# A graph-network kernel: the one-hot tiles of a group are built one step later, and ScalarE squares from PSUM

## The chip, the cores and the metric

The kernel runs on one core of a Trainium2 chip. The metric is the device time of one execution in microseconds. TensorE is called PE here, VectorE DVE, ScalarE ACT, GpSimd POOL and SyncE SP. The accumulator memory that PE writes is PSUM, the working memory is SBUF.

## What is computed

A stack of four graph networks runs over 12,500 nodes and 412,500 edges. The change touches the third one alone, an edge and node network with two rounds. Its edge part, which takes the time, is this in the reference:

```python
n = _ln(_mlp(node_feat, ...)); e = _ln(_mlp(edge_feat, ...))
for s in range(2):
    ce = concatenate([e, n[senders], n[receivers]], axis=-1)
    e = e + _ln(_mlp(ce, edge_blk_w0[s], edge_blk_b0[s], edge_blk_w1[s], edge_blk_b1[s]), ...)
    agg = segment_sum(e, receivers, num_segments=num_nodes)
    n = n + _ln(_mlp(concatenate([n, agg]), ...), ...)
```

`_mlp` is two matrix products with a SiLU between them, 64 wide; `_ln` is a normalisation over the 64 features, with gain and bias. Everything is float32.

## The kernel before

The program is a row of passes. Edge passes e0 to e5 alternate with node passes. The change touches `sorted_mlp`, which builds e2 (round 0, in the code `enc` is true) and e3 (round 1, `enc` is false). Each is a loop over 110 blocks of 3,750 edges, sorted by target.

A block has 35 cells of 128 edges, cut into five groups by `PARTS5`: four of 8 cells and one of 3. The steps of a group s in block k are these. DVE builds one-hot tiles (`picks`: three `pick` tiles and one `to_hot`, L1877 and L1878) from rows of indices that SP loads. PE multiplies them with a table that lies in SBUF as three bf16 parts, and so gathers node rows into PSUM (`gather`, L2196 to L2201). DVE copies that to SBUF (`gathered_`, L1894). PE transposes it and adds the edge state (`hidden1`); ACT applies SiLU (`act1_`, L2077). PE multiplies by the second matrix (`out1`: a bias matmul at L2229, then L2232). ACT copies the result to `unit1` (L2087) and squares it into `sq1` (L2091). DVE sums the squares (`var1`, L1915). When all five groups of a block are summed, `roots` works out 1/sqrt by 12 small instructions in a chain (from L1971 on). In the next block's round DVE scales the units (`norm1`, L1905) and PE adds them up by target (`sums`, L2243, and at the block's end `carry`, L2249 to L2251); DVE's `merge` (L1946 to L1958) brings the result together. In e2 the first edge network is worked out in the same loop, by like steps with a 0 in the name (`out0`, `var0`, `norm0` at L1885, its PE transposes `first_` and `second_`).

The order on every engine is written out by hand. `body(k)` does three things interleaved: the first network of block k (e2 alone), the gather and second network of block k-1 (`main`), and the scaling and summing of block k-2 (`out_`). PE's body runs steps s = 0 to 7: in step s it does `gather(s)`, `sums(s-1)`, `hidden1(s-2)` and `out1(s-3)`, so steps 5 to 7 hold no gather, and step 7 is `out1(4)` alone. The first six bodies are written out, then a loop takes two bodies per turn.

PSUM is short. In e2 there is one bank each for the gathered rows, for `hidden1` and for `out1` (`NB` = 1); in e3 there are two (`NB` = 2). So in e2 `gather(1)` has to wait until `gathered_(0)` has emptied the bank, and `out1(s)` waits for ACT to have read `out1(s-1)`. Every `picks` has two buffers for its tiles; it waits for the gather of two groups earlier.

SP loads the index rows for block k in two halves; the first (`load_rows`) waits for `picks` of group 1 of block k-1.

Of the kernel before, what the change touches and what calls it, by code (L numbers as in the profile page):

```python
# [107 lines left out]
def _gnn(nc, ctx, ins, out):  # L108
# [1534 lines left out]
    def sorted_mlp(st, name, rnd):  # L1643
# [3 lines left out]
        NG = len(PARTS5)  # L1647
# [81 lines left out]
        def inside(k):  # L1729
            return not isinstance(k, int) or k < BLOCKS  # L1730
# [119 lines left out]
        def vector(dve):  # L1850
# [123 lines left out]
            def body(k, x, before):  # L1974
                y = 1 - x
                new, main, out_ = enc and inside(k), mains(k, before), outs(k, before)
                for s in G_ALL:
                    if main and enc:
                        norm0(k - 1, y, s)
                    if main and s:  # L1980
                        gathered_(k - 1, y, s - 1, before - 1)
                    if main and 1 <= s < NG - 1:
                        picks(k - 1, y, s + 1, before - 1)
                    if out_:
                        norm1(k - 2, x, s)
                    if before >= 3 and s == 0:
                        merge(k - 3, y, before - 3)
                    if out_ and s == 3:
                        shifts(k - 2, x, before - 2)
                    if new and s >= 2:  # L1990
                        var0(k, x, s - 2)
                    if main and s == 4:
                        var1(k - 1, y, 0)
# [8 lines left out]
                if inside(k):  # L2002
                    windows(k, x, before)
                if inside(k):
                    picks(k, x, 0, before)
                    picks(k, x, 1, before)
                if main:
                    var1(k - 1, y, 2)
                    var1(k - 1, y, 3)
                    var1(k - 1, y, 4)  # L2010
# [5 lines left out]
        def scalar(act):  # L2016
# [18 lines left out]
            def out0_(k, x, s, before):  # L2035
# [6 lines left out]
                if s >= 2 or before:  # L2042
                    act.wait_ge(v0.sem, group_at(v0, "", k, s, 2))
                act.wait_ge(ao.sem, ao.at(f"copy{s}", k))
                act.activation(sq0[(x + s) % 2][:, 0:width(s)], unit0(x)[:, c:e, :].rearrange("p c f -> p (c f)"), ACT.Square).then_inc(ao.sem, 1)

# [32 lines left out]
            def out1_(k, x, s, before):  # L2079
# [8 lines left out]
                if s >= 2 or before:  # L2088
                    act.wait_ge(v1.sem, group_at(v1, "", k, s, 2))
                act.wait_ge(aO.sem, aO.at(f"copy{s}", k))  # L2090
                act.activation(sq1[p][:, 0:width(s)], unit1[:, c:e, :].rearrange("p c f -> p (c f)"), ACT.Square).then_inc(aO.sem, 1)  # L2091

# [36 lines left out]
        def tensor(pe):  # L2129
# [23 lines left out]

            def out0(k, x, s, before):
                if s or before:
                    pe.wait_ge(ao.sem, group_at(ao, "copy", k, s, 1))
                pe.matmul(ps_o0[:, 0:turned(s)], ones3[:, :], row3["eenc1"][:, 0:turned(s)], start=True, stop=False)
                pe.wait_ge(ah.sem, ah.at(f"{s}", k))
                for j in pairs(s):
                    mm = pe.matmul(ps_o0[:, j * LANES:(j + 1) * LANES], act0[(x + s) % 2][:, j * LANES:(j + 1) * LANES], W["eenc1"][:, :],  # L2160
                                   start=False, stop=j == pairs(s)[-1])
                mm.then_inc(to.sem, 1)
# [62 lines left out]
            def out1(k, x, s, before):  # L2225
                p = (x + s) % 2
                if s >= NB or before:
                    pe.wait_ge(aO.sem, group_at(aO, "copy", k, s, NB))
                pe.matmul(ps_o1[p % NB][:, 0:turned(s)], ones3[:, :], row3[f"eblk1_{rnd}"][:, 0:turned(s)], start=True, stop=False)  # L2229
                pe.wait_ge(aH.sem, aH.at(f"{s}", k))  # L2230
                for j in pairs(s):
# [1108 lines left out]
```

## Time and profile before

| | us |
|---|---|
| median of 3 runs | 23869.15 |
| lowest and highest | 23852.19, 23884.69 |
| the profiled execution: its time | 23884.69 |
| the profiled execution: its span | 23882.9 |
| PE busy | 18912.0 (79%) |
| DVE busy | 13514.9 (57%) |
| ACT busy | 6289.1 (26%) |
| mean granted PE clock (of full speed) | 0.766 |

The span is the time from the first to the last instruction of the profiled execution; 1.8 us lie around it. In the timelines a start is given in us from the start of the span; the idle time before an instruction stands in brackets with what ended it. "issue" means that the profile shows nothing that the engine waited for. In the 40 slices of the page e2 and e3 are the stretch in which PE is busy for 80 to 99% of the time.

### The profile page before, as it was taken

Reading aid. Unit: us, or ns where it says so; the run is one execution under the profiler, and the core shown is the slowest. Engines: PE = TensorE matmul, PEld = TensorE weight load, DVE = VectorE, ACT = ScalarE, POOL = GpSimd, SP = SyncE. Lnnn points to the kernel's source line nnn. Section 1 sums busy time; section 2 is a strip of 40 time slices with the busy share of each in tenths; the row PEclk is TensorE's granted clock in tenths of the full one; section 3 lists DMA queues with packets and bytes.
Section 4 is the critical chain, followed back from the end, with each engine's and each line's share of the span. In section 5 each row is a group of like instructions: output and inputs, shape, how many; then the busy total and the mean of one; then the engine's idle time right before and its main releaser. Section 6 shows DMA issues by size and latency. Waiting matters only on the chain. (4 is left out here: it accounts for less than half of the span.)

```text
span 23882.9 us, 721115 instructions
## 1 busy us (share of the span) xinstructions
PE 18912.0 (79%) x285234; PEld 16756.7 (70%) x285234; DVE 13514.9 (57%) x33071; ACT 6289.1 (26%) x12086; POOL 5356.2 (22%) x3991
## 2 busy tenths in 40 slices
PE   0666666666669896799999999959999999678787
PEld 0566666566558886688888888847777777578787
DVE  1788888888644444444454445445455455455555
ACT  0111111111112221355455555423333333211111
POOL 0788888888600000000000000000000000001010
PEclk9655555555567776899999999969999999755555
DMA  2222222222222221233333333324444444234344
GB/s 83 48 52 50 53 50 53 50 52 51 45 64 86 86 86 57 87 104 104 105 105 105 104 104 105 104 66 137 133 133 135 133 134 134 80 119 147 116 149 125
DMA packets 1485388, 2229.96 MB, mean 93 GB/s; under 512 B 773860, under 2 KB 961010, under 8 KB 1440840
## 3 DMA queue, kind: packets, MB, share of 16 engines
q1 hardware_dynamic: 1168296, 1839.20, 24.5%
q10 hardware_dynamic: 176604, 300.32, 3.4%
q0 software_dynamic: 139040, 67.50, 2.9%
q8 instruction: 1352, 22.15, 0.4%
q14 instruction: 96, 0.79, 0.0%
HBM read 1651.47 MB, written 551.16 MB: 92 GB/s over the span
## 5 line engine op out<-in xcount | busy, mean ns | idle before, releaser
L751 POOL DMA_INDIRECT records<-e_sort_rec,e_sort_index x3300 | 4456.2, 1350 | 1063.7 <-issue 1051.8
L2196 PE MATMUL e_s_ps_g<-e_s_parts,e_s_pick 128*128 128x64 bf16 x65340 | 2884.5, 199 | 634.2 <-issue 296.6
L2196 PEld LDWEIGHTS e_s_ps_g<-e_s_parts,e_s_pick 128*128 128x128 bf16 x65340 | 2640.2, 102 | 782.4 <-issue 473.2
L2289 POOL DMA_INDIRECT e_s_spill<-send,e_s_lists x220 | 210.4, 956 | 11056.7 <-DVE e_s_g_sb L1898 5658.1
L1894 DVE COPY e_s_g_sb<-e_s_ps_g 128x512 f32<-128x512 f32 x880 | 607.6, 690 | 2795.1 <-PE e_s_ps_h L2219 1398.7
L1318 PE MATMUL e_s_g<-e_s_parts,e_s_pick 128*128 128x16 bf16 x65340 | 1816.8, 174 | 359.2 <-DVE e_s_values L1234 226.6
L1318 PEld LDWEIGHTS e_s_g<-e_s_parts,e_s_pick 128*128 128x128 bf16 x65340 | 1778.5, 104 | 406.5 <-DVE e_s_values L1234 247.5
L2201 PE MATMUL e_s_ps_g<-e_s_window,e_s_to_hot 128*128 128x64 bf16 x23100 | 1966.8, 198 | 3.1 <-issue 2.5
L2243 PE MATMUL e_s_ps_sum<-e_s_unit,e_s_wide 128*128 128x128 f32 (+1 forms) x15400 | 1918.3, 277 | 5.7 <-DVE e_s_merged L1958 5.5
L1075 PE MATMUL e_sort_acc<-e_sort_thirds,e_sort_hot 128*128 128x48 f32 x7260 | 1574.6, 414 | 362.1 <-DVE e_sort_hot L913 362.1
L1075 PEld LDWEIGHTS e_sort_acc<-e_sort_thirds,e_sort_hot 128*128 128x128 f32 x7260 | 1556.9, 332 | 394.5 <-DVE e_sort_hot L913 394.5
L2243 PEld LDWEIGHTS e_s_ps_sum<-e_s_unit,e_s_wide 128*128 128x128 f32 x15400 | 1819.1, 193 | 6.3 <-issue 6.3
L2077 ACT ACTIVATE e_s_act<-e_s_ps_h,col_state 128x512 f32<-128x512 f32 (+1 forms) x1100 | 706.1, 642 | 2902.0 <-PE e_s_ps_h L2222 2821.9
L2201 PEld LDWEIGHTS e_s_ps_g<-e_s_window,e_s_to_hot 128*128 128x128 bf16 x23100 | 1258.7, 102 | 4.7 <-issue 4.5
L1877 DVE TENSOR_SCALAR e_s_pick<-e_s_rows,lane_below 128x1024 bf16<-128x1024 bf16 (+1 forms) x3300 | 1244.5, 434 | 0.0
L1915 DVE TENSOR_REDUCE e_s_stat<-e_s_sq 128x8 f32<-128x512 f32 (+1 forms) x1100 | 662.8, 619 | 912.8 <-ACT e_s_sq L2091 911.9
L2232 PE MATMUL e_s_ps_o<-w_eblk,e_s_act 128*128 128x128 f32 x7920 | 1175.9, 289 | 0.0
L1598 PE MATMUL e_s_psp<-e_s_wide,e_s_product 128*128 128x128 f32 x7700 | 1128.0, 320 | 1.7 <-issue 1.4
L2232 PEld LDWEIGHTS e_s_ps_o<-w_eblk,e_s_act 128*128 128x128 f32 x7920 | 966.3, 191 | 225.7 <-issue 199.4
L1585 PE MATMUL e_s_g<-e_s_parts,e_s_pick 128*128 128x16 bf16 x32670 | 898.0, 173 | 285.8 <-DVE e_s_product L1494 208.6
L1598 PEld LDWEIGHTS e_s_psp<-e_s_wide,e_s_product 128*128 128x128 f32 x7700 | 1114.2, 236 | 1.9 <-issue 1.9
L1054 PE MATMUL e_sort_y<-e_sort_window,e_sort_turned 128*125 128x128 f32 x6600 | 1067.5, 332 | 54.7 <-DVE e_sort_prod L877 51.4
(481 smaller groups left out, 33893.6 us busy)
## 6 DMA issues: line engine op xcount, KB each, us to landing
e_s_rows<-rows_d SPq DMA_DIRECT2D x330, 1088.0 KB, 5.2
e_s_hot<-hots_d SPq DMA_DIRECT2D x550, 560.0 KB, 3.6
e_s_states<-states SPq DMA_DIRECT2D x880, 256.0 KB, 4.0
e_s_to_rows<-rows_d SPq DMA_DIRECT2D x220, 608.0 KB, 6.3
e_s_rows<-rows_d SPq DMA_DIRECT2D x220, 544.0 KB, 4.7
e_s_rows<-rows_d SPq DMA_DIRECT2D x220, 512.0 KB, 5.7
e_s_to_rows<-rows_d SPq DMA_DIRECT2D x220, 512.0 KB, 6.5
states<-e_s_first_t ACTq DMA_DIRECT2D x440, 256.0 KB, 2.1
```

The costliest lines, as they stand in the source:

```text
L751: pool.indirect_dma_start(records, bass.IndirectOffsetOnAxis(ap=index[x][:, t:t + 1], axis=0), rec[x][:, t, :], None,).then_inc(written[x] ...
L1054: mm = pe.matmul(ps_y[j % 2][0:P, (n - t) * AF:(n - t + 1) * AF], turned[x][:, n, :], window[x][:, :], start=True, stop=True)
L1075: mm = pe.matmul(acc[c // ACC][:, c % ACC * SPAN * F:(c % ACC + 1) * SPAN * F], hot[:, c, :], thirds[:, c, :, :].rearrange("p h f -> p (h ...
L1318: mm = pe.matmul(to, pick[x][:, h, c * LANES:(c + 1) * LANES], parts[:, SPAN * c + h, r, :], start=h == 0 and r == 0, stop=h == SPAN - 1 a ...
L1585: mm = pe.matmul(to, pick[x][:, h, c * LANES:(c + 1) * LANES], parts[:, SPAN * c + h, r, :], start=h == 0 and r == 0, stop=h == SPAN - 1 a ...
L1598: mm = pe.matmul(ps_spread[:, 0:LANES], product[x][:, c].rearrange("p a f -> p (a f)"), wide[:, c * LANES:(c + 1) * LANES], start=c == 0, ...
L1877: dve.tensor_scalar(pick[p][:, h, 0:(f - c) * LANES], rows_[:, c * LANES:f * LANES], lane_below[:, h:h + 1], None, ALU.is_equal).then_inc( ...
L2077: act.activation(act1[p][:, 0:turned(s)], ps_h1[p % NB][:, 0:turned(s)], ACT.Silu, bias=(col_state if enc else col_state1)[:, :]).then_inc ...
L2196: pe.matmul(to_, pick[p][:, h, here], parts[:, SPAN * c + h, r, :], start=h == 0 and r == 0, stop=False)
L2201: mm = pe.matmul(to_, to_hot[p][:, here], window[:, r, 1, :], start=c == SPILL and r == 0, stop=r == 2)
L2232: mm = pe.matmul(ps_o1[p % NB][:, j * LANES:(j + 1) * LANES], act1[p][:, j * LANES:(j + 1) * LANES], W[f"eblk1{rnd}"][:, :], start=False, ...
L2243: mm = pe.matmul(ps_sum[:, 0:2 * D if enc else D], wide[s][:, (c - c0) * LANES:(c - c0 + 1) * LANES], units_of(x, c), start=c == 0, stop=F ...
```

## The change

The order of DVE's `picks` changes. Before, `picks(s+1)` stood in step s behind `gathered_(s-1)`, and the tiles of groups 0 and 1 were built at the end of the body before. Now `picks(s)` stands first in step s, and only group 0 is built at the end of the body before, behind `var1(2)`. ACT's Square reads the PSUM bank and no longer the copy in SBUF, and the wait for the copy is gone. PE's `out0` and `out1` now wait for the square where they waited for the copy, and their wait for SiLU stands ahead of the bias matmul.

```diff
@@ -1975,12 +1975,12 @@
                 y = 1 - x
                 new, main, out_ = enc and inside(k), mains(k, before), outs(k, before)
                 for s in G_ALL:
+                    if main and s:
+                        picks(k - 1, y, s, before - 1)
                     if main and enc:
                         norm0(k - 1, y, s)
                     if main and s:
                         gathered_(k - 1, y, s - 1, before - 1)
-                    if main and 1 <= s < NG - 1:
-                        picks(k - 1, y, s + 1, before - 1)
                     if out_:
                         norm1(k - 2, x, s)
                     if before >= 3 and s == 0:
@@ -2001,11 +2001,11 @@
                     var0(k, x, 4)
                 if inside(k):
                     windows(k, x, before)
+                if main:
+                    var1(k - 1, y, 2)
                 if inside(k):
                     picks(k, x, 0, before)
-                    picks(k, x, 1, before)
                 if main:
-                    var1(k - 1, y, 2)
                     var1(k - 1, y, 3)
                     var1(k - 1, y, 4)
                 if inside(k) or main:
@@ -2041,8 +2041,7 @@
                 act.activation(unit0(x)[:, c:e, :].rearrange("p c f -> p (c f)"), ps_o0[:, 0:width(s)], ACT.Copy).then_inc(ao.sem, 1)
                 if s >= 2 or before:
                     act.wait_ge(v0.sem, group_at(v0, "", k, s, 2))
-                act.wait_ge(ao.sem, ao.at(f"copy{s}", k))
-                act.activation(sq0[(x + s) % 2][:, 0:width(s)], unit0(x)[:, c:e, :].rearrange("p c f -> p (c f)"), ACT.Square).then_inc(ao.sem, 1)
+                act.activation(sq0[(x + s) % 2][:, 0:width(s)], ps_o0[:, 0:width(s)], ACT.Square).then_inc(ao.sem, 1)
 
             def first_(k, x, s, before):
                 p = (x + s) % 2
@@ -2087,8 +2086,7 @@
                 act.activation(unit1[:, c:e, :].rearrange("p c f -> p (c f)"), ps_o1[p % NB][:, 0:width(s)], ACT.Copy).then_inc(aO.sem, 1)
                 if s >= 2 or before:
                     act.wait_ge(v1.sem, group_at(v1, "", k, s, 2))
-                act.wait_ge(aO.sem, aO.at(f"copy{s}", k))
-                act.activation(sq1[p][:, 0:width(s)], unit1[:, c:e, :].rearrange("p c f -> p (c f)"), ACT.Square).then_inc(aO.sem, 1)
+                act.activation(sq1[p][:, 0:width(s)], ps_o1[p % NB][:, 0:width(s)], ACT.Square).then_inc(aO.sem, 1)
 
             def body(k, x, before):
                 y = 1 - x
@@ -2152,10 +2150,10 @@
                 mm.then_inc(th.sem, 1)
 
             def out0(k, x, s, before):
+                pe.wait_ge(ah.sem, ah.at(f"{s}", k))
                 if s or before:
-                    pe.wait_ge(ao.sem, group_at(ao, "copy", k, s, 1))
+                    pe.wait_ge(ao.sem, group_at(ao, "square", k, s, 1))
                 pe.matmul(ps_o0[:, 0:turned(s)], ones3[:, :], row3["eenc1"][:, 0:turned(s)], start=True, stop=False)
-                pe.wait_ge(ah.sem, ah.at(f"{s}", k))
                 for j in pairs(s):
                     mm = pe.matmul(ps_o0[:, j * LANES:(j + 1) * LANES], act0[(x + s) % 2][:, j * LANES:(j + 1) * LANES], W["eenc1"][:, :],
                                    start=False, stop=j == pairs(s)[-1])
@@ -2224,10 +2222,10 @@
 
             def out1(k, x, s, before):
                 p = (x + s) % 2
+                pe.wait_ge(aH.sem, aH.at(f"{s}", k))
                 if s >= NB or before:
-                    pe.wait_ge(aO.sem, group_at(aO, "copy", k, s, NB))
+                    pe.wait_ge(aO.sem, group_at(aO, "square", k, s, NB))
                 pe.matmul(ps_o1[p % NB][:, 0:turned(s)], ones3[:, :], row3[f"eblk1_{rnd}"][:, 0:turned(s)], start=True, stop=False)
-                pe.wait_ge(aH.sem, aH.at(f"{s}", k))
                 for j in pairs(s):
                     mm = pe.matmul(ps_o1[p % NB][:, j * LANES:(j + 1) * LANES], act1[p][:, j * LANES:(j + 1) * LANES], W[f"eblk1{rnd}"][:, :],
                                    start=False, stop=j == pairs(s)[-1])
```

## Rows read from the trace of the kernel before

**Rows 1.** Windows of e2 and e3: length, busy (count) by engine, clock, DMA, GB/s.
```profile
9741.00:15621.00 5880.00, 5512.70 (x76607) 4754.71 (x76606) 2916.80 (x7707) 2943.89 (x5276) 101.84 (x108) 0.98 0.31 104
16060.00:20630.00 4570.00, 4256.38 (x64956) 3537.90 (x64954) 2305.44 (x6593) 1423.83 (x2310) 102.74 (x108) 0.95 0.42 133
```

**Rows 2.** Waits of PE in e2: total, times, longest, in us.
```profile
PE e_s_ps_g L2196 <- DVE e_s_g_sb L1894: 253.3, 219, 2.3
PE e_s_ps_o L2229 <- ACT e_s_unit L2087: 80.2, 110, 0.9
```

**Rows 3.** Waits of PE in e3.
```profile
PE e_s_ps_g L2196 <- issue: 294.3, 173, 5.2
```

**Rows 4.** Timeline of PE at an e2 block's end: start, length, [idle before].
```profile
12037.52 0.39 PE L2229 MATMUL e_s_ps_o<-row_eblk,ones 3*128 3x512 bf16 x1
...
12039.69 0.28 PE L2229 MATMUL e_s_ps_o<-row_eblk,ones 3*128 3x256 bf16 x1 [0.70 <-ACT e_s_unit L2087]
...
12049.25 0.44 PE L2196 MATMUL e_s_ps_g<-e_s_parts,e_s_pick 128*128 128x64 bf16 x9 [2.18 <-DVE e_s_g_sb L1894]
```

**Rows 5.** Timeline of ScalarE at the same place.
```profile
12036.81 0.60 ACT L2087 ACTIVATE e_s_unit<-e_s_ps_o 128x512 f32<-128x512 f32 x1 [0.21 <-PE e_s_ps_o L2232]
12037.50 0.63 ACT L2091 ACTIVATE e_s_sq<-e_s_unit 128x512 f32<-128x512 f32 x1
...
12038.68 0.47 ACT L2077 ACTIVATE e_s_act<-e_s_ps_h,col_state 128x256 f32<-128x256 f32 x1 [0.55 <-issue]
12039.05 0.59 ACT L2087 ACTIVATE e_s_unit<-e_s_ps_o 128x512 f32<-128x512 f32 x1
...
12040.65 0.33 ACT L2087 ACTIVATE e_s_unit<-e_s_ps_o 128x192 f32<-128x192 f32 x1 [0.29 <-PE e_s_ps_o L2232]
12041.25 0.36 ACT L2091 ACTIVATE e_s_sq<-e_s_unit 128x192 f32<-128x192 f32 x1 [0.27 <-DVE e_s_stat L1915]
```

**Rows 6.** Timeline of VectorE at the same place.
```profile
12038.94 1.27 DVE L1877 TENSOR_SCALAR e_s_pick<-e_s_rows,lane_below 128x1024 bf16<-128x1024 bf16 x3
...
12040.53 1.53 DVE L1915 TENSOR_REDUCE e_s_stat<-e_s_sq 128x8 f32<-128x512 f32 x3
12042.16 0.20 DVE L1971 TENSOR_SCALAR e_s_stat<-e_s_stat 128x70 f32<-128x70 f32 x1
...
12048.51 0.68 DVE L1894 COPY e_s_g_sb<-e_s_ps_g 128x512 f32<-128x512 f32 x1
```

**Rows 7.** Timeline of PE in e3: one block's start, then the next one's.
```profile
18040.99 0.43 PE L2196 MATMUL e_s_ps_g<-e_s_parts,e_s_pick 128*128 128x64 bf16 x9
...
18043.79 1.98 PE L2243 MATMUL e_s_ps_sum<-e_s_unit,e_s_wide 128*128 128x64 f32 x16
18046.16 0.43 PE L2196 MATMUL e_s_ps_g<-e_s_parts,e_s_pick 128*128 128x64 bf16 x9 [0.39 <-issue]
...
18078.33 0.43 PE L2196 MATMUL e_s_ps_g<-e_s_parts,e_s_pick 128*128 128x64 bf16 x9 [2.49 <-issue]
...
18083.82 0.32 PE L2196 MATMUL e_s_ps_g<-e_s_parts,e_s_pick 128*128 128x64 bf16 x3 [2.93 <-issue]
```

**Rows 8.** Timeline of VectorE in e3 in the same two blocks.
```profile
18038.52 0.20 DVE L1971 TENSOR_SCALAR e_s_stat<-e_s_stat 128x70 f32<-128x70 f32 x1
...
18043.12 0.20 DVE L1958 COPY e_s_merged<-e_s_rest 128x64 f32<-128x64 f32 x1
...
18081.38 0.20 DVE L1958 COPY e_s_merged<-e_s_rest 128x64 f32<-128x64 f32 x1
18086.35 0.69 DVE L1894 COPY e_s_g_sb<-e_s_ps_g 128x512 f32<-128x512 f32 x1 [4.78 <-PE e_s_ps_g L2201]
```

**Rows 9.** Groups by form, ScalarE: a Square that reads PSUM.
```profile
L3165 ACT ACTIVATE n_sqd<-n_ps 125x256 f32<-125x256 f32 x50 | 19.1, 383 | 48.5 <-PE n_ps L2905 48.5
```

**Rows 10.** Windows with a low clock, one of e2, one of e3.
```profile
12095.40:12098.80 3.40, 3.40 (x70) 3.40 (x67) 3.04 (x12) 1.24 (x3) 0.00 (x0) 0.50 0.81 197
18079.00:18089.00 10.00, 7.07 (x135) 6.96 (x132) 4.64 (x14) 0.12 (x1) 0.00 (x0) 0.50 0.70 220
```

## The prediction

> **What bounds the kernel now.** I read the windows first, since the change touches two stretches only. The reader is to see there that PE is busy for 5513 of 5880 us in e2 and for 4256 of 4570 us in e3, while DVE is busy for half of either and ACT for half and a third [rows 1]. PE is the bound, and DVE or ACT matter only where PE stands still for them. So PE's waits come next. In e2 it waits 253.3 us, over 219 times, for DVE's copy of the gathered rows, and 80.2 us, once in each of the 110 blocks, for ACT's copy of an `out1` result [rows 2]. In e3 it waits for neither; there 294.3 us are "issue", 173 times, ahead of gather matmuls [rows 3]. The timelines show where in a block these waits lie. In e2 `out1(4)` comes 0.70 us late, waiting for the copy of `out1(3)`, and `gather(1)` comes 2.18 us late, waiting for `gathered_(0)` [rows 4]. Both are at the change of blocks: PE's short steps 6 and 7 outrun ACT, and then DVE's chain `var1`, `roots`, `norm`, `merge`, `gathered_(0)` is longer than PE's carry and `gather(0)`. Elsewhere in the block the steps of PE are so long that DVE waits for PE, as it does for 4.78 us ahead of a copy of gathered rows in e3 [rows 8]. So I cost the change at the change of blocks alone.
>
> **ACT and PSUM.** The square now starts without waiting for the copy's write. Before, it started 0.69 us behind the copy's start (12036.81 and 12037.50). Without the wait I take the spacing of two ACT instructions that don't depend on each other, 0.10 us less than the first one's length: a SiLU of 0.47 us is followed after 0.37 us [rows 5]. For a copy of 0.60 us that makes 0.50. A Square from PSUM is seen at 125x256 only, 19.1 us for 50, 0.38 us each [rows 9]; for 512 columns no row shows it. It has the copy's length of 0.60 from the nearest PSUM reader and at most the 0.63 of the present square [rows 5]. ACT is idle for half the time, so its saving of 0.2 us a group is worth nothing of itself.
>
> What counts is that the bank is given back after the square. Work it through in e2, at the rows shown. Copy(2) starts at 12036.81, square(2) at 37.31 and ends at 37.91; PE's `out1(3)`, which started at 37.52, can start at 37.96. From there to the start of copy(3) it took 39.05 - 37.52 = 1.53 us, so copy(3) starts at 39.49, the square at 39.99, ends at 40.59, and `out1(4)` starts at 40.64, not 39.69: 0.95 us later [rows 4, 5]. Copy(4) follows after 0.96 us at 41.60, square(4) 0.24 later and 0.34 long, to 42.18, and the reduction of three cells, some 0.35 (the least of the three that take 1.53 together), ends at 42.53. `roots` starts at 42.65, not 42.16: 0.49 us later [rows 5, 6]. In a block where DVE isn't busy until then, the whole 0.95 is handed on. So the cost is 0.49 to 0.95. In mid-block PE comes back to the bank a whole step later and the longer hold costs nothing; if a step were shorter than copy and square together, 1.1 us, it would cost the difference. In e3 there are two banks, `out1(4)` waits for square(2), and I count nothing.
>
> The wait for SiLU ahead of the bias matmul takes away the head start of 0.28 to 0.39 us that this matmul had. SiLU(3) and SiLU(4) are done before the squares of the group before are (38.68 + 0.47 against 40.59), so it costs nothing; uncovered it would be those 0.4 us.
>
> **The moved picks in e2.** One `picks` of a full group takes 12040.53 - 12038.94 = 1.59 us of DVE [rows 6]. It leaves the stretch ahead of `roots` and comes back in step 1, between `norm1(0)` and `merge` on the one side and `gathered_(0)` on the other. Does the leaving gain anything? `roots` needs `var1(4)`, and that needs square(4), which is now due at 42.18; DVE, freed of 1.59 us, only waits for it. So the gain ahead of `roots` is nothing, and the loss behind it is whole: `gathered_(0)`, which started at 12048.51, starts 0.49 + 1.59 later at 50.59, and with 0.74 from its start to the matmul, as now, `gather(1)` starts at 51.33, not 49.25 [rows 4, 6]. That is 2.08 us, and 2.54 by the upper bound. I take 2.25, times 110 blocks: 248 us. Later picks stand ahead of `gathered_`, in time in which DVE waits for PE, and cost nothing; the cover is several us.
>
> **The moved picks in e3.** Here `gather(1)` has a bank of its own and both tiles had long been built, so it followed `gather(0)` at once, at 18040.99. Now it waits for `picks(1)`, and that for `roots`, `norm1(0)` and `merge`. `merge` ends at 43.32 [rows 7, 8]. With 0.08 to the next start and 1.59 for the picks, less at most 0.2 because the squares come sooner, the tiles are there at about 44.95. `gather(1)` takes 43.79 - 40.99 = 2.80 us, to 47.75, `sums(0)` at least 1.8, and `gather(2)` starts at 49.6, not 46.16: 3.4 us later, or 3.95 if all of the present 0.39 us "issue" ahead of it stays [rows 7]. `picks(2)`, now behind `gathered_(0)` and `norm1(1)` (0.6 us each from start to start), is done by 44.95 + 1.2 + 1.59 = 47.7, in time.
>
> The other block of each pair, at the loop's turn, is different. PE stands still for 2.49 us ahead of `gather(0)` and 2.93 us within it, both "issue" [rows 7]. `merge` ends at 18081.58 and `gather(0)` only at 18086.3, so `picks(1)` fits in with 3 us to spare: nothing [rows 8]. So 55 blocks pay, and about three of those written out ahead of the loop: 58 x 3.4 = 197 us. One gain can't be excluded: SP's first half of index rows waits for `picks(1)` and moves past the second standstill; if this came of its traffic, 55 x 2.93 = 161 us go. I take zero, since the trace names no cause.
>
> **The clock.** PE's granted clock has two levels, 1.2 and 2.4 GHz. The mean is 0.98 in e2 and 0.95 in e3 [rows 1], which is about 2 x 0.02 x 5880 = 235 us and 2 x 0.05 x 4570 = 457 us at the low one. A stretch of 3.4 us at 0.50, after a block's end, is shown in e2, and one of 10 us in e3 right after the standstill of 2.49 us [rows 10, 7]. The first costs 1.7 us where PE is the bound, the second 5. In e2 the wait at `gather(1)` grows from 2.18 by 2.08 - 0.95, to 3.3 us; in e3 a new wait of 3.9 us appears. I take 0.65 us a block in e2 (bounds 0 and 1.7), since a low stretch that falls into `gather(0)` is hidden by the wait behind it: 70 us. In e3 I take 1.7 for 58 blocks (bounds 0 and 5): 99 us.
>
> **The sum.** 248 + 197 + 70 + 99 = 614 us on the profiled execution's 23,885, so 24,499. That execution is 15 us above the median of the runs shown, so against the median I say 24,485, 2.6% slower.
>
> **The rivals.**
> - *The second pass hides it.* PE's own standstills of e3 take in the new wait, as they do in every second block. For it: 173 of them, 294.3 us [rows 3]. Against: the quiet block has only 0.39 us of them [rows 7]. Then 248 + 70: 24,190.
> - *The clock drops at each longer wait and stays low.* The upper bounds: 248 + 197 + 110 x 1.7 + 58 x 5 = 922 us, 24,790. For it: the 10 us at 0.50 behind one standstill. Against: the wait of 2.18 us in e2 is followed by work, and the mean there is 0.98. The Trainium skill, "TensorE: Matmul & The Clock Gate", on HAM oscillation, says that a wait between bursts of matmuls brings the clock down to half, and that this is paid again at every repetition. By that rule this rival is the case; the trace agrees in e3's turn of the loop and only partly in e2.
> - *The picks are hidden.* DVE has room ahead of `gathered_(0)`, and only the later release of the bank costs: 110 x 0.49 = 54 us, 23,925. Against: `gather(1)` now waits on just this queue.
> - *The change does nothing to the end.* Both the freed DVE time ahead of `roots` and the later release cancel: 23,870.
> - *Faster.* The index rows move away from PE's standstills in e3, and these go, and the low clock with them: 294 + 457/2 = 522 us gained, against 445 of the first two terms and nothing for the clock: 23,790. It decides once the gain passes 445 us, so all of it must come; the standstill of 2.49 us lies ahead of the load and speaks against it.
>
> **How the numbers follow.** Forecast 0.62, second pass hidden 0.12, clock stays low 0.13, picks hidden 0.06, nothing 0.04, faster 0.03. Within 0.2%, 48 us, a measurement of this kernel can't tell a difference. Faster 0.03, within 0.04, slower 0.93. The smallest sum of the forecast's own bounds is 110 x 2.08 + 197 - 161 = 265, the largest 279 + 229 + 187 + 290 = 985. The range of 24,200 to 24,750 leaves out the picks hidden, nothing and faster (0.13) and some of the two beside the forecast.
>
> **What the profile would show.** In e2 PE waits for ACT's L2091 ahead of L2229, twice a block, together some 1.6 us, and at L2196 for L1894 some 3.3 us. In e3 PE waits at L2196 for `to_hot` L1878, near 3.9 us, in every second block, and e3 grows by some 200 us or more, e2 by some 320. The granted clock falls to some 0.97 and 0.93. If ACT's square from PSUM were much longer than 0.6 us, or if PE found its tiles ready in step 1, I'd be wrong.

## The result, and the profile after

| | before | after |
|---|---|---|
| median, us | 23871.52 (4 runs) | 24280.42 (4 runs) |
| lowest and highest | 23852.19, 23884.69 | 24269.72, 24339.84 |
| the profiled execution | 23884.69 | 24120.88 |
| e2, us | 5888 | 6133 |
| e3, us | 4572 | 4710 |

The ratio of the runs is 1.0177, with a 95% interval of 1.016 to 1.0195; the medians alone differ by 409 us, which is 1.71%. So the changed kernel is slower. The times of e2 and e3, here and below, run from the start of a pass's first matmul to that of its last, in the profiled execution. e2 grew by 245 and e3 by 138 us, together 383. The profiled execution of after is 160 us faster than that kernel's median, since passes that the change doesn't touch took some 150 us less in it than in before's (383 - 236 = 147). So I compare e2 and e3 and not the two spans. That e2 isn't itself touched by this is seen in the run `after_e3_128` below: there the untouched passes have their usual length, and e2, whose code is that of the change, takes 6133 us again. The 26 us between the 383 and the 409 aren't placed.

The windows of e2 and e3 in the changed kernel, columns as in [rows 1]:

```profile
9647.00:15780.00 6133.00, 5617.72 (x76670) 4862.92 (x76670) 2937.17 (x7708) 2836.69 (x5280) 102.53 (x109) 0.96 0.30 99
16209.00:20919.00 4710.00, 4310.60 (x65005) 3594.11 (x65002) 2314.87 (x6598) 1349.37 (x2310) 102.49 (x108) 0.94 0.42 129
```

ACT's busy time went down in both, and that bought nothing. PE's went up by 105 and 54 us for the same matmuls, and its clock down from 0.98 to 0.96 and from 0.95 to 0.94.

PE's waits in e2 (from 9735 to 15880 us, answering to [rows 2]); the lines moved by one or two, so that `gather` is L2194 and the bias matmul of `out1` L2228:

```profile
PE e_s_ps_g L2194 <- DVE e_s_g_sb L1894: 286.5, 217, 3.8
PE e_s_ps_o L2228 <- ACT e_s_sq L2089: 196.3, 218, 1.9
```

Before, the second was 80.2 us, once a block, for the copy. Now it is 196.3 us, twice a block, for the square. In e3 (from 16290 to 20850 us, answering to [rows 3]) a wait that took 1.3 us in all before has come first, and "issue" has shrunk from 294.3 to 159.5 us:

```profile
PE e_s_ps_g L2194 <- DVE e_s_to_hot L1878: 221.5, 66, 4.5
PE e_s_ps_g L2199 <- issue: 119.8, 51, 4.0
PE e_s_ps_g L2194 <- issue: 39.7, 80, 1.5
```

The end of an e2 block on PE (answering to [rows 4]):

```profile
12045.29 0.37 PE L2228 MATMUL e_s_ps_o<-row_eblk,ones 3*128 3x512 bf16 x1 [0.61 <-ACT e_s_sq L2089]
...
12048.01 0.37 PE L2228 MATMUL e_s_ps_o<-row_eblk,ones 3*128 3x256 bf16 x1 [1.27 <-ACT e_s_sq L2089]
...
12051.69 0.69 PE L2194 MATMUL e_s_ps_g<-e_s_parts,e_s_pick 128*128 128x64 bf16 x9
...
12059.30 0.43 PE L2194 MATMUL e_s_ps_g<-e_s_parts,e_s_pick 128*128 128x64 bf16 x9 [1.98 <-DVE e_s_g_sb L1894]
```

`out1(3)` now waits 0.61 and `out1(4)` 1.27 us for squares. From `out1(4)` to `gather(1)` it is 59.30 - 48.01 = 11.29 us; before it was 49.25 - 39.69 = 9.56. The nine matmuls at 12051.69 take 0.69 us instead of 0.44: `gather(0)` runs at a low clock, as this window of it shows (the third last number):

```profile
12050.90:12055.80 4.90, 4.80 (x100) 4.67 (x100) 4.13 (x16) 1.48 (x3) 0.00 (x0) 0.64 0.36 124
```

ScalarE at the same place (answering to [rows 5]), and the group of all such squares (busy us and mean ns behind the bar, answering to [rows 9]):

```profile
12044.06 0.60 ACT L2086 ACTIVATE e_s_unit<-e_s_ps_o 128x512 f32<-128x512 f32 x1 [0.72 <-PE e_s_ps_o L2230]
12044.55 0.59 ACT L2089 ACTIVATE e_s_sq<-e_s_ps_o 128x512 f32<-128x512 f32 x1
```

```profile
L2089 ACT ACTIVATE e_s_sq<-e_s_ps_o 128x512 f32<-128x512 f32 x880 | 520.5, 591 | 0.0
```

VectorE at the same place (answering to [rows 6]): `picks(1)` now stands between `merge` and `gathered_(0)`, at 12056.37.

```profile
12050.60 0.20 DVE L1971 TENSOR_SCALAR e_s_stat<-e_s_stat 128x70 f32<-128x70 f32 x1
...
12056.37 1.27 DVE L1877 TENSOR_SCALAR e_s_pick<-e_s_rows,lane_below 128x1024 bf16<-128x1024 bf16 x3
12057.56 0.48 DVE L1878 TENSOR_SCALAR e_s_to_hot<-e_s_to_rows,lane 128x1024 bf16<-128x1024 bf16 x1
...
12058.56 0.68 DVE L1894 COPY e_s_g_sb<-e_s_ps_g 128x512 f32<-128x512 f32 x1
```

Two successive blocks of e3 on PE (answering to [rows 7]), each from the start of the carry (L2247, before L2249):

```profile
18422.51 0.33 PE L2247 MATMUL e_s_ps_sum<-e_s_merged,e_s_shift 128*128 128x64 f32 x2
...
18430.47 0.65 PE L2194 MATMUL e_s_ps_g<-e_s_parts,e_s_pick 128*128 128x64 bf16 x9 [3.95 <-DVE e_s_to_hot L1878]
...
18436.64 0.43 PE L2194 MATMUL e_s_ps_g<-e_s_parts,e_s_pick 128*128 128x64 bf16 x9
...
18465.12 0.33 PE L2247 MATMUL e_s_ps_sum<-e_s_merged,e_s_shift 128*128 128x64 f32 x2
...
18466.74 0.43 PE L2194 MATMUL e_s_ps_g<-e_s_parts,e_s_pick 128*128 128x64 bf16 x9 [0.43 <-issue]
...
18469.80 0.21 PE L2199 MATMUL e_s_ps_g<-e_s_window,e_s_to_hot 128*128 128x64 bf16 x1 [2.57 <-issue]
```

In the kernel before the carry that leads to the quiet block of [rows 7] started here:

```profile
18036.80 0.33 PE L2249 MATMUL e_s_ps_sum<-e_s_merged,e_s_shift 128*128 128x64 f32 x2
```

Of each pair of blocks I call the one ahead of which the loop turns "the turn's block", and the other "the quiet block". The quiet block has the new wait of 3.95 us, and `gather(1)` behind it is slow: to `gather(2)` it takes 36.64 - 30.47 = 6.17 us, before 46.16 - 40.99 - 0.39 = 4.78. The turn's block has lost most of its first standstill: 0.43 and 2.57 us where there were 2.49 and 2.93. VectorE in the quiet block (answering to [rows 8]) shows what PE waited for; the tiles are ready when the last of these ends:

```profile
18428.64 0.20 DVE L1958 COPY e_s_merged<-e_s_rest 128x64 f32<-128x64 f32 x1
18428.75 1.27 DVE L1877 TENSOR_SCALAR e_s_pick<-e_s_rows,lane_below 128x1024 bf16<-128x1024 bf16 x3
18429.93 0.48 DVE L1878 TENSOR_SCALAR e_s_to_hot<-e_s_to_rows,lane 128x1024 bf16<-128x1024 bf16 x1
```

The length of a block, from one carry's first matmul to the next one's, as a mean over e3's loop: the quiet one went from 37.93 to 42.72 us, the turn's from 45.26 to 42.72. So of e3's cost of 4.79 us in each pair, 2.54 came back. I had foreseen the first and not the second, and most of the experiments are about the second.

### The profile page after: what moved, and what is told of

Its sections match the earlier page's. It is cut to its first block and busy times, and to the rows that moved or that the text cites. A ratio compares the mean times of both kernels' runs of the same rounds, so it can differ in the third digit from the quotient of the medians.

```text
span 24119.1 us, 719921 instructions
## 1 busy us (share of the span) xinstructions
PE 18975.2 (79%) x285234; PEld 16848.4 (70%) x285234; DVE 13543.6 (56%) x33071; ACT 6106.8 (25%) x12086; POOL 5356.8 (22%) x3991
## 5 line engine op out<-in xcount | busy, mean ns | idle before, releaser
L2194 PE MATMUL e_s_ps_g<-e_s_parts,e_s_pick 128*128 128x64 bf16 x65340 | 3019.4, 202 | 638.3 <-DVE e_s_to_hot L1878 304.6
L2194 PEld LDWEIGHTS e_s_ps_g<-e_s_parts,e_s_pick 128*128 128x128 bf16 x65340 | 2756.9, 104 | 911.8 <-issue 337.9
L1054 PEld LDWEIGHTS e_sort_y<-e_sort_window,e_sort_turned 128*125 128x125 f32 x6600 | 1003.6, 240 | 113.5 <-DVE e_sort_prod L877 82.8
```

The lines of the kernel that those rows point to most:

```text
L1054: mm = pe.matmul(ps_y[j % 2][0:P, (n - t) * AF:(n - t + 1) * AF], turned[x][:, n, :], window[x][:, :], start=True, stop=True)
L2194: pe.matmul(to_, pick[p][:, h, here], parts[:, SPAN * c + h, r, :], start=h == 0 and r == 0, stop=False)
```

## The experiments

Each ratio is against runs of the kernel before on the same chip, whose medians were between 23892 and 23945 us. The times of passes and blocks come from one profiled execution each.

**The picks alone.** Only VectorE's order is changed: the part of the change's diff in lines 1975 to 2011.

```diff
                 for s in G_ALL:
+                    if main and s:
+                        picks(k - 1, y, s, before - 1)
...
-                    if main and 1 <= s < NG - 1:
-                        picks(k - 1, y, s + 1, before - 1)
...
+                if main:
+                    var1(k - 1, y, 2)
                 if inside(k):
                     picks(k, x, 0, before)
-                    picks(k, x, 1, before)
                 if main:
-                    var1(k - 1, y, 2)
```

> Only DVE's order of picks is changed; the square, the PSUM release and PE's waits are as before. Nothing is left out of the computation. In e2 gather(1) should come 1.6 us later in each block (175 us over the pass), in e3 the quiet block of each pair should grow by 3.4 us plus up to 1.7 us at the low clock (190 to 280 us over the pass). Theory A (the shorter standstills of PE at the loop's turn in e3 come of the place of PE's instructions, which are the same here as before): the standstills of 2.5 and 2.9 us stay, the sum is 24,240 to 24,330. Theory B (they come of the index rows that are loaded later): they shrink here too, by 2.4 us a pair, and the sum is 24,100 to 24,200.

Measured: 24397.28 us, ratio 1.0205 (1.0186 to 1.0225). The interval overlaps that of the whole change, but the two passes say that the part costs more than the whole: e2 took 6096 us (+208) and e3 4837 (+265), 473 us together against 383. Its windows, and a turn's block in e3 with the quiet one after it:

```profile
9756.00:15853.00 6097.00, 5595.23 (x76670) 4838.49 (x76670) 2929.62 (x7712) 2946.32 (x5280) 102.77 (x109) 0.96 0.30 100
16281.00:21119.00 4838.00, 4332.88 (x65010) 3618.40 (x65010) 2316.76 (x6601) 1424.54 (x2310) 102.69 (x108) 0.94 0.41 126
```

```profile
18157.46 0.66 PE L2196 MATMUL e_s_ps_g<-e_s_parts,e_s_pick 128*128 128x64 bf16 x9 [2.77 <-issue]
...
18161.85 0.25 PE L2196 MATMUL e_s_ps_g<-e_s_parts,e_s_pick 128*128 128x64 bf16 x3 [1.33 <-issue]
...
18204.54 0.44 PE L2196 MATMUL e_s_ps_g<-e_s_parts,e_s_pick 128*128 128x64 bf16 x9 [3.76 <-DVE e_s_to_hot L1878]
```

The new wait is there in full, and the standstill ahead of `gather(0)` stays: over 51 turns of the loop it is 2.67 us on average, 2.58 in the kernel before and 0.41 in the change. In this kernel the index rows of SP move exactly as in the change. The turn's block takes 44.61 us, 0.65 less than before; the other 1.9 us of the change's gain don't come from the picks or the index rows.

**The square alone.** ScalarE and TensorE as in the change (squares from PSUM, PE waiting for them, the wait for SiLU first), VectorE as before. ScalarE's part for `out1`:

```diff
-                act.wait_ge(aO.sem, aO.at(f"copy{s}", k))
-                act.activation(sq1[p][:, 0:width(s)], unit1[:, c:e, :].rearrange("p c f -> p (c f)"), ACT.Square).then_inc(aO.sem, 1)
+                act.activation(sq1[p][:, 0:width(s)], ps_o1[p % NB][:, 0:width(s)], ACT.Square).then_inc(aO.sem, 1)
```

> Only the square from PSUM, the later release of the bank and PE's order of waits are changed; DVE's order is as before. Nothing is left out. In e2 I expect 0.5 to 0.95 us more in each block, 55 to 105 us, with the wait ahead of L2228 now on the square, and a part of it hidden where DVE's chain is the longer one. In e3 Theory A (place of PE's instructions) has the block at the loop's turn shorter by some 2.5 us, 135 us over the pass, so the sum is 23,790 to 23,850, equal or a little faster than before. Theory B (index rows) has e3 unchanged, and the sum is 23,920 to 23,980.

Measured: 23958.3 us, ratio 1.0014 (1.0005 to 1.0024); e2 5953 us (+65), e3 4510 (-62).

```profile
9758.00:15711.00 5953.00, 5600.93 (x76667) 4847.69 (x76668) 2926.66 (x7709) 2837.28 (x5280) 102.78 (x109) 0.96 0.32 102
16147.00:20658.00 4511.00, 4237.13 (x65010) 3508.43 (x65010) 2304.12 (x6602) 1349.88 (x2310) 102.85 (x108) 0.96 0.43 135
```

Two effects cancel here. The turn's block takes 42.64 us, as in the change: so the gain belongs to this half. But a quiet block takes 39.38 us, 1.45 more than before, with a standstill of its own within `gather(2)`, in most quiet blocks:

```profile
18108.93 0.42 PE L2194 MATMUL e_s_ps_g<-e_s_parts,e_s_pick 128*128 128x64 bf16 x9 [1.26 <-issue]
```

**The order of PE's waits alone.** The bank is still released by the copy; only the wait for SiLU stands ahead of the bias matmul, here in `out1` and in the same way in `out0`.

```diff
             def out1(k, x, s, before):
                 p = (x + s) % 2
+                pe.wait_ge(aH.sem, aH.at(f"{s}", k))
                 if s >= NB or before:
                     pe.wait_ge(aO.sem, group_at(aO, "copy", k, s, NB))
                 pe.matmul(ps_o1[p % NB][:, 0:turned(s)], ones3[:, :], row3[f"eblk1_{rnd}"][:, 0:turned(s)], start=True, stop=False)
-                pe.wait_ge(aH.sem, aH.at(f"{s}", k))
```

> Only the order of two waits on PE is changed: the wait for SiLU stands ahead of the wait for the copy and of the bias matmul, and both still name the copy. Nothing is left out. As work this should be worth nothing. Theory A (place): PE's stream of instructions grows by some separate wait instructions, the loop of e3 moves, and e3 is faster by some 135 us, the sum 23,720 to 23,770. Theory B: no change, 23,870 within 0.2%.

Measured: 23759.73 us, ratio 0.9934 (0.9917 to 0.995), faster than before; e2 5855 us (-33), e3 4429 (-143). The quiet block takes 37.82 us, the turn's block 42.63. PE at the loop's turn:

```profile
18083.30 0.43 PE L2196 MATMUL e_s_ps_g<-e_s_parts,e_s_pick 128*128 128x64 bf16 x9 [0.37 <-issue]
...
18086.29 0.21 PE L2201 MATMUL e_s_ps_g<-e_s_window,e_s_to_hot 128*128 128x64 bf16 x1 [2.50 <-issue]
```

This is the change's turn (0.43, 2.57), with nothing of VectorE's, ScalarE's or SP's code changed. Set beside the square alone, this run also prices the longer hold of the bank: 5953 - 5855 = 98 us in e2, 0.9 us a block.

What did the order of waits do? The compiled program has 91 more PE instructions than before, all of them separate waits: 53 lie ahead of e2's loop, 5 in it, and 86 ahead of e3's loop; none lies in e3's loop. So e3's loop starts 86 PE instructions later and is as long as before. The same holds for the change and for the square alone; in the picks alone PE's program is no longer than before. Later runs move the loops and change nothing else.

**The picks with two groups kept.** The whole change, but `picks(1)` is still built at the end of the body before. The edit is shown against the changed kernel.

```diff
-                    if main and s:
+                    if main and s >= 2:
                         picks(k - 1, y, s, before - 1)
...
                     picks(k, x, 0, before)
+                    picks(k, x, 1, before)
```

> The whole change, but picks of group 1 are again built at the end of the body before, and only groups 2 to 4 move to the head of their steps. Nothing is left out. If, as I hold, only picks(1) costs anything of the move, gather(1) in e3 follows gather(0) again without a wait, in e2 only the later release is left, and the sum is that of the square alone within 30 us: 23,790 to 23,850. If moving the other groups costs too, it lies 50 us or more above that run.

Measured: 23990.29 us, ratio 1.0027 (1.0017 to 1.0036); e2 5963, e3 4551 us. That is 0.13% above the square alone, where the full change is 1.63% above it. So `picks(1)` behind `merge` is what costs. The later picks are hidden but for some 30 us (23990 against 23958, with intervals that overlap; e3 took 40 us more).

**The loops' place.** In the kernel before, PE executes N more instructions ahead of e2's loop: 2N waits that have long been fulfilled, two on an instruction.

```diff
             pe.wait_ge(table_split, again * 15 + 15)
+            for _ in range(2 * N if enc else 0):
+                pe.wait_ge(flushed, again * 3 + 3)
```

> The kernel before, with 86 instructions added to PE's stream ahead of e2's loop that wait for a semaphore long reached; no work is changed or left out. They bring e3's loop to the very place, counted in PE's instructions, that it has in the changed kernel and in the run with the waits alone (86 further on). Theory A (place): e3 is faster by the same 140 us as in that run, its standstill ahead of gather(0) falls from 2.5 to some 0.4 us, and the sum is 100 to 170 us below before. Theory B (it was the order of the waits itself): no change.

> As the run with 86 added instructions, with 43. Theory A: e3's standstills differ from before and from the shift by 86, and each of e2, e3, e4 and e5 may move by up to 2 or 3%. I can't say which way. Theory B: nothing moves by more than 20 us.

> As the run with 86 added instructions, with 128. Theory A: the passes' times move with the shift, and in e3 the second standstill of the loop's turn comes earlier or falls into the next stretch of instructions. Theory B: nothing moves by more than 20 us.

> As the run with 86 added instructions, with 192. Theory A: as there; with 256 the place would be that of before again, so 192 should lie between the shift by 128 and before. Theory B: nothing moves by more than 20 us.

| N | median, us | ratio (95%) | e2 | e3 | e3's blocks: quiet, turn |
|---|---|---|---|---|---|
| 0 (before) | 23924.98 | 1 | 5888 | 4572 | 37.93, 45.26 |
| 43 | 23972.22 | 1.0019 (1.0009 to 1.003) | 5855 | 4635 | 39.52, 44.92 |
| 86 | 23855.21 | 0.9971 (0.9959 to 0.9984) | 5839 | 4514 | 39.59, 42.50 |
| 128 | 23893.55 | 0.9987 (0.9977 to 0.9998) | 6202 | 4198 | 37.76, 38.28 |
| 192 | 23705.18 | 0.9906 (0.9886 to 0.9926) | 5904 | 4289 | 38.33, 39.37 |

N = 192 has two runs alone. The runs with N = 86 and 128 are the ones to read. With 86, e3's loop lies where it lies in the change, and the turn's block takes 42.50 us: the gain of 2.5 us is there without any part of the change. One of its turns:

```profile
18038.07 0.43 PE L2198 MATMUL e_s_ps_g<-e_s_parts,e_s_pick 128*128 128x64 bf16 x9 [0.44 <-issue]
...
18040.88 0.21 PE L2203 MATMUL e_s_ps_g<-e_s_window,e_s_to_hot 128*128 128x64 bf16 x1 [2.32 <-issue]
```

The quiet block doesn't follow the place alone. It takes 39.59 us here and 37.82 with the order of waits alone, at the same place, so e3 gained 58 us here and 143 there; I had expected the same 140 in both. With 128 the turn's block is only half a microsecond longer than the quiet one and e3 is 375 us faster, but e2's loop, moved as well, is 314 us slower. The windows of the run with 128, and two standstills of one turn in its e2:

```profile
9804.00:16007.00 6203.00, 5632.51 (x76670) 4882.14 (x76670) 2926.30 (x7708) 2949.89 (x5280) 101.98 (x108) 0.94 0.30 98
16441.00:20639.00 4198.00, 4123.89 (x65010) 3399.32 (x65010) 2302.62 (x6601) 1424.54 (x2310) 102.46 (x108) 1.00 0.46 145
```

```profile
12104.47 0.90 PE L2141 MATMUL e_s_ps_h<-ident,e_s_lists 128*128 128x128 f32 x3 [3.71 <-issue]
...
12108.92 0.53 PE L2198 MATMUL e_s_ps_g<-e_s_parts,e_s_pick 128*128 128x64 bf16 x7 [2.17 <-issue]
```

With the standstills the low clock goes too: 1.00 in this e3 against 0.95 before, 0.94 in this e2 against 0.98.

**Both loops at the best of these places (`best`).** 86 more instructions ahead of e2's loop, and 42 more ahead of e3's.

```diff
+            for _ in range(172 if enc else 84):
+                pe.wait_ge(flushed, again * 3 + 3)
```

> The kernel before with 86 added instructions that wait for a semaphore long reached ahead of e2's loop on PE and 42 more ahead of e3's; no work is changed or left out. By the passes of the runs with a shift alone, e2 should take some 5,840 us (as with 86) and e3 some 4,200 us (as with 128), against 5,888 and 4,572 before: 420 us less, a ratio of about 0.982. If place in e3 depended on something that e2's code leaves behind, e3 would not come below 4,500.

Measured: 23548.98 us (23519.11 to 23557.61), ratio 0.9838 (0.9822 to 0.9855): faster than both kernels, with no work taken away.

```profile
9762.00:15613.00 5851.00, 5487.19 (x76670) 4726.55 (x76670) 2918.76 (x7708) 2949.74 (x5280) 101.85 (x108) 0.98 0.32 104
16048.00:20258.00 4210.00, 4129.73 (x65010) 3403.93 (x65010) 2302.28 (x6595) 1423.93 (x2310) 102.89 (x108) 1.00 0.46 144
```

**The changed kernel with e3's loop at that place (`after_e3_128`).** The change, with 42 instructions more ahead of e3's loop.

```diff
+            for _ in range(0 if enc else 84):
+                pe.wait_ge(flushed, again * 3 + 3)
```

> The changed kernel with 42 added instructions of the same kind ahead of e3's loop, which bring that loop to the place at which the kernel before has e3 in 4,200 us. If the moved picks(1) costs what its wait shows wherever PE doesn't stand still of itself, both blocks of a pair now take 38.0 + 3.4 to 4.8 us, e3 4,560 to 4,710 us, against 4,710 in the changed kernel: the good place is worth 0 to 150 us here and not 375, because the wait for picks(1) takes what the standstills gave back. If instead the waits overlapped little, e3 would fall by 300 us or more.

Measured: 24359.07 us, ratio 1.0177 (1.016 to 1.0194), the ratio of the change as it is. e2 took 6133 us and e3 4733. The window of e3, and its waits from 16470 to 21000 us:

```profile
16352.00:21086.00 4734.00, 4299.60 (x65010) 3578.23 (x65010) 2310.88 (x6596) 1349.61 (x2310) 103.18 (x108) 0.95 0.42 128
```

```profile
PE e_s_ps_g L2196 <- DVE e_s_to_hot L1878: 371.1, 106, 4.1
PE e_s_ps_g L2196 <- issue: 33.6, 92, 1.7
```

"issue" ahead of these matmuls is 33.6 us here, yet nothing is won: the wait for `picks(1)`, which was mostly in every second block, is in nearly every block now (106 instead of 66). It had been hidden behind the standstills of the turn. At this place the change costs e3 4733 - 4210 = 523 us, and not 138. Against `best` the kernel is 3.4% slower (24359 to 23549 us), though e2's loop doesn't lie at the same place in the two.

**What the standstills are.** The queue of kind instruction moves one packet for 16.4 KB (22.15 MB in 1352 packets, kernel before). In the kernel before one of its packets starts at 18075.48 and one at 18080.73; PE's two standstills of [rows 7] begin at 18075.84 and 18080.89. The queue's row in two windows of 0.3 us around those starts, 18075.3 to 18075.6 and 18080.6 to 18080.9 (packets, MB, share of 16 engines):

```profile
q8 instruction: 1, 0.02, 19.2%
...
q8 instruction: 1, 0.02, 36.0%
```

Over e3 of before (16300 to 20400 us) there are 105 gaps of PE of over 1 us. In 103 of them a packet of this queue starts between 1.5 us ahead of the gap and its end, where 0.13 packets a microsecond would by chance leave about six in ten without one. In e2 of before (9800 to 15500 us), whose long gaps mostly end with DVE's copy, 23 of 85 have one. In e3 of `best` (16300 to 20100 us) 11 such gaps are left, all 11 with a packet. PE mostly goes on 2.2 to 3.4 us after the packet's start. The queue's row doesn't say for which engine a packet is. But what moves the standstills is the place of PE's own code, so I take it that PE stands waiting for instructions. The Trainium skill, "Runtime: NRT & Kernel Launch", section on instruction fetch mechanics, says that instructions are fetched in blocks of 16 KiB, 256 instructions, and that a taken branch to a block that isn't held stops the engine until the block has come. The packet of 16.4 KB agrees with it, and so does the place, the loop's turn. If such blocks are behind the effect of the place, a shift by 256 changes nothing. This was tried on the kernel before with N = 256 (the first edit below), and on `best` with 256 more ahead of e2's loop (the second).

```diff
+            for _ in range(512 if enc else 0):
+                pe.wait_ge(flushed, again * 3 + 3)
...
+            for _ in range(684 if enc else 84):
+                pe.wait_ge(flushed, again * 3 + 3)
```

> The kernel before, with 256 more wait instructions of PE (two waits each, 512 waits in all, all of them long fulfilled) ahead of e2's loop and none more ahead of e3's, so that both loops lie 256 PE instructions later than in the kernel before. What is known of the place so far: e2 took 5888 us at the old place, 5855, 5840, 6203 and 5905 us with 43, 86, 128 and 192 instructions more; e3 took 4572 us, and 4636, 4515, 4198 and 4290. In the traces nearly every standstill of PE called issue of over 1 us in e3 goes along with one packet of the instruction queue, which moves 16.4 KB at a time (22.15 MB in 1352 packets); PE goes on 2.2 to 3.4 us after that packet's start. Theory P (the place counts within a block of instructions that is fetched at once, and 256 instructions are a block): both loops are back at the same place within a block, so e2 takes 5888 us within 40 and e3 4572 us within 50, and the ratio is 1.000 within 0.002. Rival Q (the place counts in some other way, by the distance from the program's start or another block length): e2 and e3 take any of the times seen between 5840 and 6203 and between 4198 and 4636 us; a ratio under 0.995 or over 1.005, or e3 under 4450 us, speaks for Q. The Trainium skill, Runtime: NRT & Kernel Launch, section Instruction fetch mechanics, states blocks of 16 KiB, which are 256 instructions, and a stall at a taken branch whose target is not in the window held; theory P is that rule.

> The kernel called best (86 instructions ahead of e2's loop, 42 more ahead of e3's; 23548.98 us, ratio 0.9838, e2 5851 us, e3 4210 us), with another 256 ahead of e2's loop: 342 and 42. Theory P: the same as best, e2 5851 us within 40, e3 4210 us within 50, ratio 0.984 within 0.002. Rival Q: the gain of e3, 362 us, is gone for the greater part or e2 comes out at another of the times seen; ratio between 0.985 and 1.005 or over.

Measured: 23920.57 us, ratio 1.001 (1.0001 to 1.002), and 23547.74 us, ratio 0.9854 (0.9838 to 0.987). The windows of the first, then e3's of the second:

```profile
9833.00:15711.00 5878.00, 5514.78 (x76670) 4755.61 (x76670) 2916.09 (x7708) 2946.76 (x5280) 102.19 (x108) 0.98 0.31 104
16140.00:20699.00 4559.00, 4260.60 (x65010) 3542.73 (x65010) 2308.13 (x6601) 1424.59 (x2310) 102.97 (x108) 0.95 0.42 133
```

```profile
16090.00:20289.00 4199.00, 4124.89 (x65010) 3401.23 (x65010) 2303.10 (x6597) 1424.04 (x2310) 102.79 (x108) 1.00 0.46 145
```

The times of both loops are back: e2 5878 and e3 4558 us against 5888 and 4572; in the second run e3 4198 against 4210 in `best`. Shifts of 43 to 192 had moved a pass by up to 375 us; one of 256 moves it by 14. Shifts of 128 and 192 didn't give the old times back, so it is the place within 256 instructions that counts.

## Why the prediction was right, and where it missed

The forecast was 24,485 us, 614 us on top of before; measured are 24,280 us, 409 more. The direction and the mechanism of the likeliest case came out; the cost was put half as large again as it is.

**ACT and PSUM: right.** A square of 512 columns from PSUM was put at 0.60 us and takes 0.591; the spacing to the copy, put at 0.50 for want of a dependence, is 44.55 - 44.06 = 0.49. PE waits for the square twice a block; I said some 1.6 us together, it is 196.3 / 110 = 1.8.

**The picks in e2: right.** From `out1(4)` to `gather(1)` it is 1.73 us more than before, which is the 1.59 of `picks(1)` and 0.14. The pass grew by 245 / 110 = 2.23 us a block, so 0.50 is left for the later `out1(3)` and `out1(4)`; against the kernel with the order of waits alone, whose e2 loop lies at the same place, it is 278 / 110 = 2.53 and 0.80. Both lie within the bounds I gave (0.49 to 0.95). The term was 248 us; the pass grew by 245, which is 278 for the work and 33 back for the order of waits and the place. So that the total of the pass is nearly the term is in part luck. That nothing is won ahead of `roots` is borne out by the two-groups run: the change differs from it by the place of `picks(1)` alone, and e2 by 6133 - 5963 = 170 us, 1.55 us a block, which is nearly the whole of the 1.59.

**The clock in e2: mis-sized, 70 us for 30 at most.** The clock fell as said (0.96, I had 0.97), and PE was busy 105 us longer. But the low stretch falls into `gather(0)`, which was 4.05 us long (12051.69 to 12055.74, the start of its successor) for 2.8 at the full clock, and behind it PE waits for VectorE's chain anyway. The wait at `gather(1)` is 1.98 us where I had expected 3.3; the missing 1.3 us are the slower `gather(0)`. I had named this cover and then still charged 0.65 us a block. Beyond the 248 us of the term before, 278 - 248 = 30 us are left in e2 for the clock and for errors of that term together.

**The picks in e3, quiet block: right.** `gather(2)` starts 14.13 us behind the carry, before 9.36 (46.16 - 36.80): 4.77 us later, of which 1.39 are the low clock in `gather(1)` and 3.38 the wait (predicted 3.4). The wait of 3.95 us stands at L1878 (predicted 3.9).

**The clock in e3: nearly right.** In the block shown it is 1.4 us instead of 1.7, which makes some 81 us for 58 blocks instead of 99.

**The turn of the loop: the step that failed.** "I take zero, since the trace names no cause." It was -2.54 us in 55 blocks, -140 us. The bound of 161 us that I kept was of the right size, but I had tied it to the traffic of the index rows and to the second standstill. It is the first that went, and the picks alone, with the same index rows, keep it. The cause is the part of the edit that I had costed at nothing, the order of PE's two waits. It makes PE's program longer and moves e3's loop by 86 instructions, and with that most of the first of two standstills for instructions goes. The same order of waits alone shows it (turn's block 42.63 us), and so does a mere shift by 86 instructions (42.50). With this term the sum for e3 is 197 + 81 - 140 = 138 us, which is what was measured. Without it the corrected sum would still lie in the range I gave; what I hadn't foreseen is that the cost depends on the place at all.

**The rivals.** "The second pass hides it" (24,190) didn't come: the quiet block pays in full. The turn's block did hide its own `picks(1)`, as I had it in the forecast, and `after_e3_128` shows that it does so only as long as PE stands still there. That the clock stays low (24,790) didn't come: the stretches were short, though the Trainium skill, "TensorE: Matmul & The Clock Gate", on HAM oscillation, has the price paid again at each repetition. The trace agrees so far as such stretches come again and again, in `gather(0)` of e2 and `gather(1)` of e3, but in e2 they cost little, being covered. The faster rival (23,790) named the right room, the standstills and the low clock behind them: `best` wins 396 us against before, 362 of them in e3. It named the wrong lever, the index rows.

**My own expectations.** The picks alone came out 67 us above the upper end of what I gave, of which some 56 are the slower median of that chip's runs of the kernel before. For the square alone I had expected it to be as fast as before or faster, and found +0.14%. The turn's gain came; what I had left out are the 98 us that the bank's later release costs in e2 and the new standstill in e3's quiet blocks. The shift by 86 gained 58 us in e3 where I had expected 140, by the like standstill.

**What stays open.** The runs show that the place of a loop within 256 instructions decides how long PE stands still at its turn, and they don't show by what rule: e3 is best at 128 and e2 worst. Nor do they show what else counts in the quiet block of e3. The loop starts at the same place with the order of waits alone, with the square alone and with the shift by 86; PE stands still for over 0.5 us in 8, 43 and 41 of 50 quiet blocks, and most of these standstills end some 2.4 us after the start of an instruction packet. All kernels here tell the compiler of the loop's back edge (`hint_back_edge=True`, L90); none was run without.

## What to carry to other kernels

Where a chain of one engine ends in the release that the bounding engine waits for, an instruction put into it costs its full length in every block, as the 1.59 us of `picks(1)` did in e2, however idle that engine is on average; look at what stands directly ahead of the release. And before an edit's effect on a tuned loop is read, ask whether it changed the number of instructions ahead of the loop or in it: here waits in another order were worth -0.7%, and 128 idle instructions moved one pass by -8% and the other by +5%. Compare variants at the same place, or try a few places for each, before an edit is given the blame or the credit.

## What the runs showed of the hardware that had not been expected

A wait can cost or save time without ever being waited for, by the instruction it adds. The two standstills shown at the loop's turn begin within 0.4 us after the start of an instruction packet of 16.4 KB, and PE's gaps with such a packet mostly last to 2.2 to 3.4 us after its start. With the loop moved by 128 instructions "issue" ahead of gather matmuls fell in e3 from 294.3 us [rows 3] to 57, and e3 from 4572 to 4198 us, of which the clock's rise from 0.95 to 1.00 is a part. A move by 256 instructions gave the old times back within 14 us in each pass. And the place isn't all: with e3's loop at the same place, e3 took 4429 us in one kernel and 4514 in another.
